# A step of its own for a weight scaling, seven fewer keep-warm matmuls before the first transpose, and a new static order

## What was changed

The scaling of `wo` becomes a step `wo_scale`, with a place of its own in the order, ahead of the first `w_high`. IDLE ahead of the first transpose goes from 11 to 4, and all of IDLE from 68 to 50. Every entry of PLAN and ROOM is replaced; the diff shows a few of them for layer A, and IDLE in full.

```diff
 PLAN = {
     "A": {
...
-        "x_turn": ((6.51,), (9.44,)),
...
-        "fill_k": ((0.02,), (17.23,)),
...
-        "bias": ((15.00,), (29.44,)),
-        "w_high": ((19.04,), (22.74,)),
-        "w_low": ((24.24,), (26.84,)),
...
-        "scores": ((16.61, 18.34, 20.16, 21.97), (25.59, 27.24, 29.32, 31.51)),
...
+        "x_turn": ((6.28,), (10.00,)),
...
+        "fill_k": ((8.44,), (14.71,)),
...
+        "bias": ((26.54,), (17.64,)),
+        "w_high": ((20.79,), (22.70,)),
+        "wo_scale": ((18.30,), ()),
+        "w_low": ((23.94,), (27.20,)),
...
+        "scores": ((16.27, 17.18, 19.92, 21.68), (25.30, 27.16, 29.08, 31.06)),
...
 ROOM = {
-    ("x_turn", "A", 0, 0): (2,), ("project", "A", 0, 0): (7,), ("project", "A", 0, 1): (0,),
...
+    ("x_turn", "A", 0, 0): (7,), ("project", "A", 0, 0): (6,), ("project", "A", 0, 1): (4,),
...
 IDLE = {
-    ("x_turn", "A", 0, 0): 11, ("project", "A", 0, 0): 1, ("x_turn", "A", 1, 0): 1, ("project", "A", 1, 0): 9,
-    ("k_turn", "A", 0, 0): 2, ("q_turn", "A", 0, 0): 3, ("scores", "A", 0, 0): 5, ("q_turn", "A", 0, 1): 4,
-    ("q_turn", "A", 1, 0): 1, ("values", "A", 1, 1): 1, ("maxima", "B", 0, 1): 2, ("x_turn", "B", 1, 0): 2,
-    ("project", "B", 1, 0): 3, ("maxima", "B", 0, 3): 2, ("scores", "B", 0, 1): 1, ("k_turn", "B", 1, 0): 1,
-    ("q_turn", "B", 1, 0): 2, ("maxima", "B", 1, 0): 1, ("values", "B", 0, 2): 1, ("o_turn", "B", 0, 1): 1,
-    ("m_turn", "B", 1, 0): 5, ("scores", "B", 1, 0): 3, ("a_turn", "B", 0, 0): 3, ("m_turn", "B", 1, 1): 1,
-    ("o_turn", "B", 1, 0): 2,
+    ("x_turn", "A", 0, 0): 4, ("project", "A", 0, 0): 1, ("x_turn", "A", 1, 0): 2, ("project", "A", 1, 0): 4,
+    ("k_turn", "A", 0, 0): 5, ("k_turn", "A", 0, 1): 1, ("q_turn", "A", 0, 0): 2, ("scores", "A", 0, 0): 1,
+    ("scores", "A", 0, 1): 1, ("values", "A", 0, 0): 4, ("values", "A", 0, 1): 1, ("x_turn", "F", 0, 0): 2,
+    ("maxima", "B", 0, 1): 1, ("x_turn", "B", 1, 0): 1, ("project", "B", 1, 0): 3, ("scores", "B", 0, 0): 1,
+    ("maxima", "B", 0, 3): 2, ("o_turn", "B", 0, 0): 1, ("maxima", "B", 1, 0): 1, ("values", "B", 0, 2): 1,
+    ("o_turn", "B", 0, 1): 2, ("m_turn", "B", 1, 0): 3, ("scores", "B", 1, 0): 4, ("a_turn", "B", 0, 0): 2,
 }
 
 
@@ -1202,10 +1203,12 @@
 
                     dve.wait_ge(loaded[("w1", "w3")[n]], 16)
                     dve.tensor_copy(w13_hi[:, :, n, :], (w1, w3)[n]).then_inc(w_hi_ready, 1)
-                    if n == 1:
-                        dve.wait_ge(loaded["late"], 16)
-                        dve.tensor_scalar(wout["B"], wout["B"], 4 * (1.0 - LAMBDA_INIT), None, ALU.mult
-                                          ).then_inc(wo_ready, 1)
+
+                def wo_scale(layer, s, i):
+
+                    dve.wait_ge(loaded["late"], 16)
+                    dve.tensor_scalar(wout["B"], wout["B"], 4 * (1.0 - LAMBDA_INIT), None, ALU.mult
+                                      ).then_inc(wo_ready, 1)
 
                 def lam(layer, s, i):
                     dve.wait_ge(lam_ready, 1)
@@ -1221,7 +1224,7 @@
                          "rms": rms, "q_scale": q_scale, "split": split, "rope_sin": rope_sin,
                          "qt_keep": qt_keep, "max_keep": max_keep, "ot_keep": ot_keep, "tokens": tokens, "rope_sum": rope_sum,
                          "mean": mean, "residual": residual, "gates": gates_of, "hidden": hidden,
-                         "w_high": w_high, "scales": scales, "shifts": shift, "lam": lam, "fill_q": fill_q,
+                         "w_high": w_high, "scales": scales, "shifts": shift, "lam": lam, "fill_q": fill_q, "wo_scale": wo_scale,
                          "identity_copy": identity_copy}
                 for name, layer, s, i in order(steps):
                     steps[name](layer, s, i)
```

More of the change, by code:

```diff
@@ L66 @@
[L66 to L77, removed]
@@ L78 @@
-        "lo": ((13.05, 14.33), (21.38, 22.06)),
-        "v_keep": ((9.90,), (18.28,)),
-        "bias": ((15.00,), (29.44,)),
-        "w_high": ((19.04,), (22.74,)),
-        "w_low": ((24.24,), (26.84,)),
[L83 to L86, removed]
-        "scores": ((16.61, 18.34, 20.16, 21.97), (25.59, 27.24, 29.32, 31.51)),
@@ L88 @@
[L88 to L95, removed]
@@ L96 @@
-        "at_keep": ((28.84,), (38.54,)),
-        "out_project": ((29.84,), (39.05,)),
-        "residual": ((30.49,), (39.82,)),
+        "stats": ((4.80,), (6.70,)),
+        "aggregate": ((5.33,), (8.63,)),
+        "guard": ((5.63,), (9.36,)),
+        "rstd": ((6.22,), (9.82,)),
+        "norm": ((5.70,), (9.43,)),
+        "x_turn": ((6.28,), (10.00,)),
+        "xt_keep": ((6.70,), (10.59,)),
+        "project": ((7.18, 7.82), (11.09, 11.73)),
+        "qkv_keep": ((8.11, 8.83), (12.47, 13.00)),
@@ new lines @@
+        "fill_q": ((0.60,), (17.28,)),
+        "identity_copy": ((6.09,), ()),
+        "fill_k": ((8.44,), (14.71,)),
+        "scales": ((7.12,), ()),
+        "shifts": ((9.82,), (18.57,)),
+        "lam_exp": ((57.94,), ()),
+        "lam": ((76.73,), ()),
+        "square": ((9.48, 9.80), (13.64, 13.97)),
+        "sums": ((9.96, 10.28), (14.09, 14.41)),
+        "root": ((10.40, 10.85), (14.77, 14.96)),
+        "over": ((10.94, 11.20), (15.09, 16.69)),
+        "rms": ((11.46, 11.79), (16.95, 19.27)),
@@ new lines @@
+        "q_scale": ((10.59,), (14.72,)),
+        "fill_v": ((6.87,), (15.60,)),
+        "split": ((12.13, 13.53), (18.93, 20.45)),
+        "lo": ((12.64, 14.04), (19.61, 22.02)),
+        "v_keep": ((17.28,), (18.57,)),
+        "bias": ((26.54,), (17.64,)),
+        "w_high": ((20.79,), (22.70,)),
+        "wo_scale": ((18.30,), ()),
+        "w_low": ((23.94,), (27.20,)),
+        "k_turn": ((13.51, 14.10), (22.20, 22.58)),
+        "kt_keep": ((14.29, 15.15), (24.17, 24.65)),
+        "q_turn": ((14.91, 15.28), (22.95, 26.70)),
@@ new lines @@
+        "qt_keep": ((15.49, 16.09), (23.94, 27.47)),
+        "scores": ((16.27, 17.18, 19.92, 21.68), (25.30, 27.16, 29.08, 31.06)),
+        "exps": ((16.93, 17.83, 18.74, 19.64, 20.55, 21.45, 22.36, 23.26),
+                   (25.84, 26.74, 27.70, 28.87, 29.77, 30.68, 31.59, 33.06)),
+        "values": ((19.00, 20.77, 23.48, 24.39), (28.17, 30.14, 32.42, 34.33)),
+        "ot_keep": ((20.11, 22.02, 24.59, 25.50), (29.28, 31.93, 33.53, 35.44)),
+        "o_turn": ((25.83, 26.26), (33.80, 36.04)),
@@ L99 @@
+        "over_sums": ((26.47, 26.97), (35.91, 36.68)),
+        "tokens": ((26.76, 27.26), (36.92, 37.21)),
+        "a_turn": ((27.86,), (37.89,)),
+        "at_keep": ((28.60,), (38.31,)),
+        "out_project": ((29.61,), (38.82,)),
+        "residual": ((30.26,), (39.46,)),
     },
     "F": {
[L101 to L139, removed]
+        "stats": ((30.71,), (40.77,)),
+        "aggregate": ((31.24,), (41.30,)),
+        "guard": ((32.26,), (43.40,)),
@@ new lines @@
+        "rstd": ((32.50,), (43.64,)),
+        "norm": ((31.54,), (41.83,)),
+        "x_turn": ((32.12,), (42.74,)),
+        "xt_keep": ((32.54,), (43.16,)),
+        "high": ((32.80,), (44.23,)),
+        "low": ((33.73,), (44.87,)),
+        "logits": ((33.42,), (44.78,)),
+        "lg_keep": ((34.04,), (45.39,)),
+        "tops": ((34.44,), (46.34,)),
+        "shifted": ((34.72,), (47.81,)),
+        "index": ((34.80,), (47.03,)),
+        "gate_exp": ((34.92,), (48.47,)),
+        "picks": ((35.84,), (47.90,)),
@@ new lines @@
+        "masks": ((36.08,), (49.11,)),
+        "chosen": ((36.37,), (49.39,)),
+        "total": ((35.77,), (49.04,)),
+        "share": ((36.45,), (49.48,)),
+        "share_rstd": ((36.85,), (49.68,)),
+        "weights": ((36.57,), (49.60,)),
+        "gates": ((37.13,), (51.16,)),
+        "squares": ((37.42,), (51.47,)),
+        "up": ((35.33, 36.48, 37.18, 38.11, 39.48, 40.40, 41.11, 42.04, 43.63),
+                   (46.49, 50.09, 50.79, 51.50, 52.64, 54.64, 56.23, 57.16, 58.98)),
+        "tanh": ((36.24, 37.62, 38.57, 39.11, 40.87, 41.41, 42.50, 43.43, 44.53),
+                   (47.40, 51.67, 52.21, 53.01, 53.82, 55.55, 57.14, 58.06, 59.88)),
@@ new lines @@
+        "raised": ((37.50, 38.47, 39.80, 41.50, 42.22, 43.07, 43.99, 45.68, 46.01),
+                   (48.07, 52.34, 53.31, 54.28, 54.62, 56.84, 59.40, 60.37, 60.70)),
+        "hidden": ((37.95, 38.92, 40.25, 42.55, 43.47, 44.32, 44.84, 46.52, 47.29),
+                   (48.52, 52.79, 53.76, 54.95, 55.81, 58.88, 59.85, 61.04, 61.55)),
+        "hid_turn": ((39.26, 40.19, 41.82, 43.41, 45.16, 45.82, 47.20, 47.42, 48.53),
+                   (52.42, 55.35, 55.57, 56.94, 57.86, 59.68, 61.09, 61.76, 63.04)),
@@ L140 @@
+        "hid_keep": ((39.68, 40.61, 42.24, 43.97, 45.58, 46.24, 47.94, 48.20, 48.95),
+                   (53.55, 56.09, 56.35, 57.68, 58.60, 60.96, 61.78, 62.18, 63.46)),
+        "down": ((42.96, 44.33, 45.38, 46.04, 47.63, 48.08, 48.74, 49.19, 49.64),
+                   (55.78, 58.08, 58.53, 60.27, 61.31, 62.59, 63.26, 63.70, 64.15)),
+        "residual": ((50.29,), (64.86,)),
     },
     "B": {
```

(119 more changed lines are left out.)

## The program it belongs to

```python
x = x + attn_a(layernorm(x), Wqkv, bqkv, Wproj, bproj, qn_w, kn_w)   # 16 heads of 8, rms-normed q and k
x = x + ffn(layernorm(x), gate_w, w1, w2, w3, w1s, w2s, w3s)         # shared expert + top 2 of 8
x = x + attn_b(layernorm(x), Wq, Wk, Wv, Wo, lambda_q1, lambda_k1, lambda_q2, lambda_k2)
x = x + ffn(layernorm(x), gate_w, w1, w2, w3, w1s, w2s, w3s)
# end of attn_b:
attn = jnp.einsum('bhts,bhsd->bhtd', diff, v)
attn = attn * jax.lax.rsqrt(jnp.mean(attn * attn, axis=-1, keepdims=True) + 1e-05)
attn = attn * (1.0 - LAMBDA_INIT)
return attn.transpose(0, 2, 1, 3).reshape(b, t, e) @ Wo.T
```

## The kernel as it stood

| what | value |
|---|---|
| profiled execution | 138.32 us; span of the slowest core 136.5 us |
| PE, DVE, ACT, POOL busy | 125.0, 106.7, 87.2, 44.3 us |
| PE busy in 30:60, 60:80, 80:136.5 | 29.5 of 30, 18.7 of 20, 50.9 of 56.5 us |
| DVE busy in 15:20, 20:25, 25:30 | 4.43, 4.48, 5.00 of 5 us |
| keep-warm matmuls (L511) | 80, 24.7 us busy, 8.6% of the chain that ended last |
| chain at 26 to 31 us | the second `w_hi` cast, `late` 1.76 us, the cast of `qt` 0.61 us, then scores |
| DVE residual addition, 128x256, at 35.09 us | 0.42 us |
| ACT idle before its exponentials at 30.61 us | 1.82 us, released by PE |

### Its profile

One profiled execution on the slowest core, in us unless ns is written; L12 is line 12 of the kernel. 1 busy time (PEld: TensorE's weight loads), 2 busy tenths in 40 slices (PEclk: granted clock), 3 DMA queues, 4 the chain that ended last, 5 costly groups with the idle time before them and its releaser, 6 DMA issues.

```text
span 136.5 us, 3350 instructions; the slowest of 8 cores (133.7 to 136.5 us)
## 1 busy us (share of the span) xinstructions
PE 125.0 (92%) x1144; PEld 91.9 (67%) x1144; DVE 106.7 (78%) x357; ACT 87.2 (64%) x200; POOL 44.3 (32%) x72
## 2 busy tenths in 40 slices
PE   6998998879999999999999699798898999999992
PEld 2343554546469999989974247344455799999991
DVE  3457988985669999899899990789754899879951
ACT  4012299949956885387843859851789777636940
POOL 3143292794130050126103242344532475220000
PEclk9999999999999999999999959999999999999999
DMA  3669800000000000000000000000000000001001
GB/s 103 154 178 255 290 28 7 0 0 5 0 0 5 2 0 0 7 0 0 0 0 5 0 2 5 0 0 0 0 5 5 5 0 0 0 0 43 2 0 38
DMA packets 1968, 3.91 MB, mean 29 GB/s; under 512 B 160, under 2 KB 1184, under 8 KB 1952
## 3 DMA queue, kind: packets, MB, share of 16 engines
q1 hardware_dynamic: 1664, 3.09, 7.8%
q10 hardware_dynamic: 288, 0.61, 2.1%
HBM read 3.44 MB, written 0.26 MB: 27 GB/s over the span
## 4 chain that ended last, share of the span: by engine, by line
PE 70%; DVE 19%; ACT 5%; issue 4%; DVEq 0%
PE psum L677 12%; PE psum L511 9%; PE psum L605 8%; PE psum L657 7%; PE psum L659 6%; PE psum L658 6%; PE psum L667 6%; DVE qs L991 5%; PE psum L542 3%; PE psum L536 3%; ACT probs L751 2%; PE psum L592 2%; PE psum L616 2%; PE psum L572 2%; PE psum L635 2%
## 5 line engine op out<-in xcount | busy, mean ns | idle before, releaser
L751 ACT ACTIVATE probs<-psum 128x1024 f32<-128x1024 f32 x32 | 30.9, 1034 | 5.4 <-PE psum L592 5.3
L511 PE MATMUL psum<-warm 128*128 128x512 bf16 x80 | 24.7, 429 | 3.9 <-DVE qs L991 1.8
L772 ACT ACTIVATE probs<-psum,half_gates 128x128 f32<-128x128 f32 x72 | 21.6, 371 | 9.6 <-DVE half_squares L1142 4.8
L657 PE MATMUL psum<-w_hi,x_hi 128*128 128x256 f32 x72 | 22.3, 310 | 0.0
L1170 DVE SCALAR_TENSOR_TENSOR probs<-probs,half_squares,psum 128x128 f32<-128x128 f32 x72 | 20.8, 342 | 0.3
L991 DVE TENSOR_REDUCE qs<-psum 128x4 fp32r<-128x1024 f32 x16 | 19.0, 1220 | 1.7 <-PE psum L572 1.6
L659 PE MATMUL psum<-w_hi,x_lo 128*128 128x256 f32 x72 | 20.1, 280 | 0.0
L658 PE MATMUL psum<-w_lo,x_hi 128*128 128x256 f32 x72 | 20.1, 279 | 0.0
L677 PE MATMUL psum<-w,probs 128*128 128x128 f32 x144 | 19.9, 276 | 0.0
L814 POOL TENSOR_TENSOR rstd<-vare,minus_half 128x2 f32<-128x2 f32 x8 | 5.7, 708 | 41.2 <-DVE vare L923 41.2
L677 PEld LDWEIGHTS psum<-w,probs 128*128 128x128 f32 x144 | 17.9, 191 | 0.0
(11 more groups left out here) (119 smaller groups left out, 206.8 us busy)
## 6 DMA issues: line engine op xcount, KB each, us to landing
w<-in_w SPq DMA_DIRECT2D x3, 576.0 KB, 7.1
late<-in_late SPq DMA_DIRECT2D x1, 776.0 KB, 9.5
small<-in_small ACTq DMA_DIRECT2D x1, 344.0 KB, 5.0
front<-in_front ACTq DMA_DIRECT2D x1, 256.0 KB, 3.9
x<-in_x SPq DMA_DIRECT2D x2, 128.0 KB, 4.7
out<-x SPq DMA_DIRECT2D x2, 128.0 KB, 2.0
```

Source lines behind the costliest of these rows:

```text
L511: pe.matmul(banks(step)[:, 0:512], warm[:, 0:P], warm[:], start=True, stop=True)
L657: pe.matmul(to_c, x_hi_c, hi, start=True, stop=False)
L751: act.activation(probs[s][:, 2 * (g % 4):2 * (g % 4) + 2, :, :].rearrange("p j c s -> p (j c s)"), banks(("scores", layer, s, g // 2), g % ...
L772: ins = act.activation(to[:, c, :], of[:, c, :], ACT.Tanh, scale=half_gates[s][:, c, e:e + 1])
```

## On the chip

Run time went down by 2.7%.

The changed kernel takes 134.96 us (median of 5, 133.17 to 135.39) against 138.19 us (138.16 to 138.29): ratio 0.9733, 95% interval 0.9702 to 0.9763. The profiled execution after is the 133.17 us one; its slowest core spans 131.4 us, against 136.5 us of the execution profiled before.

The account below looks back on a forecast made before the run. It took TensorE to bound the start, DVE's nearly full chain 12 to 31 us, and TensorE, 90% busy or more, from 30 us on. Sum: 138.3 - 1.6 (head) - 0.8 (scaling) = 135.9 us, range 133.9 to 138.2 us.

Parts of the forecast that it names:

- the head of the kernel: Start, up to the first exponentials: keep-warm matmuls hold TensorE to 9.28 us; seven fewer give 1.6 us, 2.5 at most.
- the step that everything up to them merely waits for the first transpose: Head: everything behind the first transpose, up to the first exponentials, waits for it, so the full 1.6 us counts.
- The scaling: DVE chain, 12 to 31 us: scaling placed ahead of GpSimd's subtraction costs some 0.3 us, not 1.84; 0.8 us counted.
- the new orders: From 30 us on, TensorE 90% busy or more: they move little work, nothing expected on the mean, error 1 us.
- the clock loss in layer B: Layer B, core 4 at granted clock 0.988: with fewer keep-warm matmuls the dip can vanish or strike more cores.
- The feared way to the other side: Head or layer B: TensorE at half rate eats both gains, adds a 2 us dip, 139.0 us; slower given 0.12.

Follow-up runs that it names:

- the two named parts alone: Kernel before, old order and banks, with 4 for 11 keep-warm matmuls ahead of the first transpose and the scaling as its own step: 135.21 us, ratio 0.9823.

## Review

### Why the prediction was right, and where a term was off

The forecast was 135.9 us with a range of 133.9 to 138.2 us; 134.96 us lies in it, 0.9 us below the point.

**Main cause: the head of the kernel.** The prediction said that 23 keep-warm matmuls, and nothing else, hold back the first transpose, and that seven fewer give 1.6 us. With 4 in place of 11 ahead of the transpose as the only edit, the kernel took 136.06 us instead of 138.2 us. The first transpose moved from 8.31 to 6.71 us on the mean of the cores, the first exponentials from 19.30 to 17.94 us, and from there to the last residual addition (called the passage here) every core with full clock took 112.4 to 112.5 us as before. So the transposes gained the 1.6 us, but the exponentials only 1.36 us: the step that everything up to them merely waits for the first transpose did not hold on cores with an early transpose, where DVE first took the statistics of the second sample, whose input lands at 7.10 us, and reached the first sample's copy later. In the changed kernel the first exponentials stand at 17.67 us, 1.63 us earlier than before. That this is the predicted 1.6 us is luck: 0.27 us of it (17.94 against 17.67 us, one profile of each) are the rest of the change, which takes them from 11.0 us behind a late transpose to 10.7 us. The slowest core gains more than the mean: with seven fewer matmuls the latest core's exponentials moved from 20.11 to 18.25 us, as the spread of the first transposes over the cores went from 1.63 to 0.94 us.

**The scaling.** The prediction put down its 1.84 us to a collision with GpSimd's subtraction on the expert weights, expected 0.3 us elsewhere, and counted 0.8 us of the 1.5 us. Moved alone it took 0.22 us (0.16 us in the changed kernel) and the passage fell from 112.46 to 111.59 us, 0.87 us; the kernel took 137.05 us. Put back in the changed kernel it cost 0.76 us of passage. The collision can be read off: the subtraction began at 26.16 us and its first half takes 2.65 us, to 28.81 us, and the scaling ended at 27.07 + 1.84 = 28.91 us. With the scaling put back the two ends were 25.84 and 25.92 us. DVE was held until GpSimd's instruction was over. The Trainium skill, SBUF — State Buffer, "SBUF: two separate sides", says that the port pair which DVE and GpSimd share is "an exclusive lock, not a bandwidth split", held for the whole instruction, by a GpSimd operation or by one of DVE in a two-port mode or with two inputs in SBUF; both traces agree for the scaling. DVE's cast of the expert weights beside the same subtraction took 1.34 us, the same as without it, so the collision is not one of any two instructions; in which mode either of them ran is not shown.

**The term that was missing: the new order.** The prediction said that behind 30 us the new orders bring nothing on the mean, within 1 us, because TensorE is over 90% busy and they move little work; ahead of 30 us it had no term for them. They bring 0.85 us of passage: with the two named parts alone it is 111.59 us, with the whole change 110.74 us. Of these, 0.39 us are there at the end of the first sample's layer A, at 31 us: it comes 14.1 us behind the first exponentials in the old order and 13.7 us in the new one, with the new keep-warm counts as with the old ones. The other 0.46 us come in layer B and behind it and need the order together with its counts: the whole passage is 111.48 us in the new order with old counts, 112.24 us in the old order with new counts. A busy TensorE was weak ground: behind 30 us on core 4, 9.6 of its 99.1 busy us were keep-warm matmuls, and it was idle for another 7.4 us. Which moves bring the time, and whether the PSUM banks have a part in it, stays open.

**The sum.** 1.36 us for the seven matmuls, 0.87 us for the scaling, and 0.27 + 0.85 us for the order with its counts are 3.35 us, against 138.19 - 134.96 = 3.23 us measured. The forecast's 2.4 us lacked the last term, 1.12 us, and had the first 0.24 us too large.

**The lost clock.** The prediction left open whether the clock loss in layer B would vanish or spread. It did neither. In a second set of 13 executions of the kernel before, the five in which no core had a mean clock of 0.988 or less took 136.6 to 136.8 us, the other eight 138.2 to 138.5 us. Of the changed kernel's five, one was of the first kind (133.17 us) and four of the second (134.9 to 135.4 us). Both levels moved down by about the same, 3.5 and 3.3 us, the first of them by a single execution. The feared way to the other side, TensorE at half rate in the head or in layer B, is real but did not happen here: the same new counts in the old order cost 2.8 us (137.99 against 135.21 us), and in their profile four of eight cores ran at half rate for 3.4 us from 19 or 20 us on.

### What to carry to other kernels

Matmuls that only keep a clock up stand in a queue like any others: compare the moment the first real input is ready (6.09 us here) with the moment the engine is free (9.28 us), and cut there first. Treat their counts as part of the order and never carry them to another one. Where a short DVE operation takes many times its usual length, look at what GpSimd runs beside it, and place it elsewhere. Compare kernels whose cores lose clock at random by sections on undisturbed cores, not by the median alone.

### What the runs showed of the hardware

- With the same supply of matmuls from 1.18 us on, the 23 of the kernel before took 6.48 to 8.10 us, depending on the core. TensorE worked through four a microsecond up to 4 us on core 6 and up to 7 us on core 4, and through six or seven behind that. So the rate rises at another moment on each, although the granted clock reads 1.00 from the start. The Trainium skill, TensorE: Matmul & The Clock Gate, Part 1, says of the number of slow matmuls that it is "run-variable" from one start to the next; the cores here agree.
- The loss in layer B has the same shape in every profile that has one: 3.4 us at half rate, 0.9 to 1.3 us of time. Here core 0 of the kernel in which only the first count was changed, at 1.2 instead of 2.4 GHz after a stretch in which TensorE was busy for 0.21 of 1 us:

```profile
75.00:76.00 1.00, 0.21 (x8) 0.27 (x9) 1.00 (x2) 0.38 (x1) 0.00 (x0) 1.00 0.00 0
76.00:77.00 1.00, 0.96 (x16) 0.53 (x20) 1.00 (x3) 0.61 (x1) 0.27 (x1) 0.68 0.00 0
77.00:78.00 1.00, 1.00 (x16) 0.20 (x4) 1.00 (x2) 1.00 (x2) 1.00 (x2) 0.50 0.03 8
78.00:79.00 1.00, 1.00 (x9) 0.57 (x5) 0.86 (x3) 0.32 (x1) 0.14 (x1) 0.50 0.00 0
```

  That core's passage was 131.15 - 17.37 = 113.78 us, against 112.46 us. Which cores it strikes changes from execution to execution: 9 of 40 cores over five executions of the changed kernel.
- GpSimd's side can be lengthened as well. In the changed kernel its addition of 256 elements took 1.47 us on core 1, where DVE began the scaling 0.74 us into it, and so on seven of the eight cores. On core 3 it had ended 0.01 us before the scaling began, and took 0.72 us:

```profile
17.80 0.72 POOL L828 TENSOR_TENSOR x<-x,small 128x256 f32<-128x256 f32 x1
...
18.53 0.16 DVE L1210 TENSOR_SCALAR late<-late 128x128 f32<-128x128 f32 x1
```

  DVE's memset of 1024 elements ran beside both, so it was not what held GpSimd. The scaling took 0.16 us in both; whether it or the cast behind it did it is not shown.
